# Plain attention on Trainium2: order of scores and maximum pairs per half, and sums over 512 columns

## What was changed

The half becomes: two scores, both maximum pairs, two scores, one block of sums over 512 columns. In halves 13 to 15 and in half 4 (MERGE_AT) the second pair stays behind the second two scores.

```diff
-            def av(g, half, part):
+            def av(g, half):
...
-                    pe.wait_ge(s_e, (n + 1) * HG)
-                columns = slice(part * (CH // 2), (part + 1) * (CH // 2))
+                pe.wait_ge(s_e, (n + 1) * HG)
                 for h in range(HG):
-                    ins = pe.matmul(psO[VW * h:VW * h + VH, columns], v[g % 2][:, j, h, :],
-                                    pr[n % SLOTS_P][:, h, columns], start=(j == 0 and part == 0), stop=(j == TB - 1),
-                                    skip_group_check=True)
-                if part == 1:
-                    ins.then_inc(s_av, 1)
+                    ins = pe.matmul(psO[VW * h:VW * h + VH, :], v[g % 2][:, j, h, :], pr[n % SLOTS_P][:, h, :],
+                                    start=(j == 0), stop=(j == TB - 1), skip_group_check=True)
+                ins.then_inc(s_av, 1)
...
                     next_pair(g, half, 0)
-                    earlier(g, half, 0)
+                    if half < 13 and half != MERGE_AT:
+                        next_pair(g, half, 1)
                     if half == MERGE_AT and g:
                         merge_turn(g - 1)
                     if half == 14 and g + 1 < G:
                         max_turn(g + 1)
                     two_scores(g, half, 2)
-                    next_pair(g, half, 1)
-                    earlier(g, half, 1)
+                    if half >= 13 or half == MERGE_AT:
+                        next_pair(g, half, 1)
+                    earlier(g, half)
```

More of the change, by code:

```diff
@@ L642, in two_scores @@
                             ins.then_inc(s_s, 1)
-            def av(g, half, part):
+            def av(g, half):
                 n = g * HALVES + half
                 cq, j = half // TB, half % TB
[L647 to L653, removed]
-                    pe.wait_ge(s_e, (n + 1) * HG)
-                columns = slice(part * (CH // 2), (part + 1) * (CH // 2))
-                for h in range(HG):
-                    ins = pe.matmul(psO[VW * h:VW * h + VH, columns], v[g % 2][:, j, h, :],
-                                    pr[n % SLOTS_P][:, h, columns], start=(j == 0 and part == 0), stop=(j == TB - 1),
-                                    skip_group_check=True)
-                if part == 1:
-                    ins.then_inc(s_av, 1)
+                if half == 0:
+                    pe.wait_ge(stacks.s_v, g + 1)
+                if j == 0 and n:
+                    pe.wait_ge(s_ev, g * 2 + cq)
+                pe.wait_ge(s_e, (n + 1) * HG)
+                for h in range(HG):
+                    ins = pe.matmul(psO[VW * h:VW * h + VH, :], v[g % 2][:, j, h, :], pr[n % SLOTS_P][:, h, :],
+                                    start=(j == 0), stop=(j == TB - 1), skip_group_check=True)
+                ins.then_inc(s_av, 1)
             def tops_of(g):
@@ L682, in exp_group, with earlier @@
                     two_scores(g, half, 2)
-                    next_pair(g, half, 1)
-                    earlier(g, half, 1)
-            def earlier(g, half, part):
+                    if half >= 13 or half == MERGE_AT:
+                        next_pair(g, half, 1)
+                    earlier(g, half)
+            def earlier(g, half):
                 if half:
-                    av(g, half - 1, part)
+                    av(g, half - 1)
                 elif g:
-                    av(g - 1, HALVES - 1, part)
+                    av(g - 1, HALVES - 1)
             def next_pair(g, half, n):
@@ L709, in _ @@
                 exp_group(g)
-            for part in range(2):
-                av(G - 1, HALVES - 1, part)
+            av(G - 1, HALVES - 1)
             merge_turn(G - 1)
```

## The program it belongs to

```python
qkv = jnp.einsum('bnd,ed->bne', z, W_qkv).reshape(b, n, k, 3, Dh).transpose(3, 0, 2, 1, 4)
q, kk, v = qkv[0], qkv[1], qkv[2]
scores = jnp.einsum('bhnd,bhmd->bhnm', q, kk) / sqrt(Dh)
A = softmax(scores, axis=-1)
out = jnp.einsum('bhnm,bhmd->bhnd', A, v)
```

## Baseline

| what | value |
|---|---|
| time, median of 3 (lowest to highest) | 1949.12 us (1948.93 to 1949.85) |
| the profiled execution: its time, its span | 1953.6 us, 1951.8 us |
| PE / ACT / DVE busy, share of the span | 84% / 75% / 61% |
| L734 exponentials, x1024 | 556.4 us busy; 188.0 us idle before, 186.6 of it released by PE psS L638 |
| L658 sums, 128x256 f32, x4096 | 317.4 us busy; 4.9 us idle before |
| L638 scores, x1024 on each of two operand tiles | 213.3 and 207.7 us busy |
| L607 maximum pairs, x1024 | 212.3 us busy; 31.3 us idle before |
| L753 maximum reductions, x512 | 617.7 us busy, mean 1222 ns |
| 300 to 500 us: PE, DVE, ACT busy | 195.20, 184.75, 158.17 us of 200.00; granted clock 1.00 |

### Its profile

How to read it: one execution, slowest core, us unless ns; L and a number is a source line. 1 busy time by engine, 2 the same in 40 slices (tenths; PEclk the granted TensorE clock), 3 DMA queues, 4 the chain that set the end, 5 groups by cost and what they waited for, 6 DMA issues and landing times. The chain is left out here.

```text
span 1951.8 us, 33268 instructions
## 1 busy us (share of the span) xinstructions
PE 1640.6 (84%) x12863; PEld 638.9 (33%) x12948; DVE 1185.6 (61%) x2109; ACT 1458.1 (75%) x2516; POOL 231.5 (12%) x255
## 2 busy tenths in 40 slices
PE   5489999999999999853788988888888888882994
PEld 3122222222222222232234333433333333231673
DVE  8899999999999997188254543455354433124112
ACT  4167787777887778722899999999999999991221
POOL 4400000000000000002000100010000113303454
PEclk9589999999999999966999999999999999996997
DMA  4300111000000000043111131113012212232133
GB/s 136 122 2 26 32 37 34 27 26 26 26 26 26 26 26 5 11 193 107 55 49 50 57 106 49 50 41 119 25 40 70 82 61 73 73 94 56 58 98 112
DMA packets 72078, 113.86 MB, mean 58 GB/s; under 512 B 9282, under 2 KB 58376, under 8 KB 66288
## 3 DMA queue, kind: packets, MB, share of 16 engines
q1 hardware_dynamic: 66672, 94.97, 15.5%
q0 software_dynamic: 5248, 16.75, 2.3%
HBM read 73.58 MB, written 37.95 MB: 57 GB/s over the span
## 5 line engine op out<-in xcount | busy, mean ns | idle before, releaser
L734 ACT ACTIVATE probs<-psS 128x512 f32<-128x512 f32 x1024 | 556.4, 596 | 188.0 <-PE psS L638 186.6
L753 DVE TENSOR_REDUCE max_of_halves<-psM 128x2 f32<-128x1024 f32 x512 | 617.7, 1222 | 46.7 <-PE psM L607 17.3
L1439 ACT ACTIVATE exps<-cpsS 128x1024 bf16<-128x1024 f32 x512 | 536.7, 1083 | 18.2 <-PE cpsS L1209 16.3
L1209 PE MATMUL cpsS<-rotary_stack 128*128 128x512 bf16 x965 | 288.6, 387 | 78.4 <-ACT exps L1439 73.3
L658 PE MATMUL psO<-probs,plain_v 128*9 128x256 f32 x4096 | 317.4, 382 | 4.9 <-issue 2.3
L1449 ACT ACTIVATE cprobs<-cpsS 128x1024 f32<-128x1024 f32 x256 | 276.3, 1079 | 26.2 <-PE cpsS L1196 21.8
L607 PE MATMUL psM<-plain_top 64*128 64x512 bf16 x1024 | 212.3, 395 | 31.3 <-DVE max_of_halves L753 22.7
L1192 PE MATMUL cpsS<-rotary_stack 128*128 128x512 bf16 (+3 forms) x742 | 190.0, 330 | 38.5 <-ACT cprobs L1449 36.9
L638 PE MATMUL psS<-plain_top 64*128 64x512 bf16 x1024 | 213.3, 388 | 7.4 <-issue 6.1
L638 PE MATMUL psS<-plain_rest 64*128 64x512 bf16 x1024 | 207.7, 378 | 0.0
L1209 PEld LDWEIGHTS cpsS<-rotary_stack 128*128 128x128 bf16 x1024 | 73.6, 98 | 265.4 <-ACT exps L1439 221.9
(11 more groups left out here) (264 smaller groups left out, 1601.4 us busy)
## 6 DMA issues: line engine op xcount, KB each, us to landing
rotary_stack<-q_parts SPq DMA_DIRECT2D x48, 192.0 KB
rotary_stack<-q_rot_parts SPq DMA_DIRECT2D x48, 192.0 KB
rotary_stack<-k_parts SPq DMA_DIRECT2D x48, 192.0 KB
rotary_stack<-k_rot_parts SPq DMA_DIRECT2D x48, 192.0 KB
plain_top<-q_parts SPq DMA_DIRECT2D x64, 96.0 KB
plain_top<-k_parts SPq DMA_DIRECT2D x64, 96.0 KB
tokens_taken<-sent_rows POOLq DMA_DIRECT2D x4, 1048.0 KB, 8.0
e_x<-tokens_taken SPq DMA_DIRECT2D x16, 262.0 KB, 3.8
```

The lines of the kernel that those rows point to most:

```text
L734: act.activation(pr[n % SLOTS_P][:, h, :], psS[u % RING][:, :], ACT.Exp, scale=SCALE).then_inc(s_e, 1)
L753: dve.tensor_reduce(mh[g % 2][:, :, hh, t, kh:kh + 1].rearrange("p e o -> p (e o)"), psM[n % 2][:, :, :], AX.X, ALU.max).then_inc(s_r, 1)
L1209: ins = pe.matmul(to[:, kh, :], q[:, x, y_ * P:(y_ + 1) * P], k[:, x, kh * CH:(kh + 1) * CH], start=True, stop=True)
L1439: act.activation(ex[d % EX][:, :, :], psS[n % 3][:, :, :], ACT.Exp, scale=SCALE, accum_out=den[:, at:at + 1]).then_inc(s_e, 1)
```

## A guess before measuring

TensorE's queue and the three-bank score loop bound the kernel almost equally; the change makes each half a serial loop. 256 halves at 0.14 us (some 36), plus up to 14, less hiccups: about 34 us, so 1983 us, range 1945 to 2008.

## Timing with the edit

Slower: a run takes 2.6% more time than it did.

The changed kernel takes 2002.50 us (median of 8 runs, 1999.27 to 2004.96) against 1949.51 us for the kernel before beside it: a ratio of 1.0264, 95% interval 1.0252 to 1.0276. It is slower. One slow run of the kernel before, beside the last two experiments, took 3896.55 us and is left out, and the median of the other six there is 1951.16 us.

A forecast was written before the change was run, and what follows sets the result against it.

The forecast's parts named there:

- TensorE's work shrinks: Sums of a half: one long block saves 0.15 us over two, and one switch to sums saves about 0.1 us.
- The half becomes a serial chain: Each half: scores, exponential, second scores and sums run one behind the other, 2.79 to 2.85 us against 2.66.
- The second pair in four halves of sixteen: In four halves of sixteen a maximum pair of 0.22 us also lies in the loop, up to 14 us in all.
- the mis-sized term: Steady half of the first attention: 0.14 us more in each of 256 halves, some 36 us.
- first step, scores to exponential: First part of the serial loop in a half: from scores to their exponential, 0.64 to 0.70 us.
- the step from exponential to the released score: Second part of the serial loop in a half: from exponential to second scores, 0.61 us.
- the step from scores to sums: Third part of the loop: second scores to sums, 0.79 - 0.22 = 0.57 us, as no pair stands between.
- The irregular waits of the old order: Hiccups that the kernel before already pays for, deducted from the added time, leaving about 34 us in sum.
- The way to the other side: Second scores' bank comes free earlier, TensorE keeps 0.25 us for half of the halves, near 1925 us; chance of faster 0.16.

The follow-up runs named there:

- the last two experiments: Kernel before with only both maximum pairs put together, 1988.74 us; and kernel before with one-bank maxima and four score banks, 1941.64 us.

## Review

### Why the time rose, and why the forecast was right in direction and short in size

**The main cause.** The change makes the kernel 2.64% slower (ratio 1.0264) because the new order leaves TensorE waiting for a score bank. With three banks, the second of the next two scores may be written only when the first exponential is done, 0.69 + 0.65 = 1.34 us after the first two scores started (0.69 us from the scores to their exponential, 0.65 us from there to the score that it releases; I call this the bank loop). The new order puts only the scores and two maximum pairs into that time, 0.87 us, and all the sums behind it. In the steady half TensorE stands still for 0.47 us, which is more than the 0.23 us of its own work that the change saves and the 0.04 us that it waited before, and the half goes from 2.66 to 2.86 us; the stage has 256 halves. With a fourth score bank (the maximum buffers cut to one bank each, so that half the maxima and merged sums are left out) the changed kernel went from 1999.91 to 1912.86 us, one run of each; only the number of banks differs between the two.

**TensorE's work shrinks: right, for a partly wrong reason.** The prediction put 0.15 us saved on one long block in place of two, and about 0.1 us on one switch from scores to sums. TensorE's own half did shrink: without its waits it was 2.66 - 0.04 = 2.62 us before and 2.86 - 0.47 = 2.39 us after, and 2.37 us with four banks when nothing waited. But the saving isn't in the 512 columns: the changed kernel with two adjacent blocks of 256 took 2003.13 us, the same, and the two blocks cost 0.98 us together, where two parted blocks cost 0.55 each. The saving of some 0.23 us is one switch fewer each way between scores and sums: 0.12 us for the stretch of sums, which I put on the way back to scores, and about 0.10 us on the way to the sums (0.54 us from scores to sums, where two steps of 0.22 would be 0.44).

The Trainium skill, "TensorEngine Tiling (Array Packing)", section "Key Properties", says that a change of tiling mode drains TensorE. The traces fit this: 0.22 us from start to start within scores and pairs, 0.10 us more on the way to the sums, 0.12 us more for the stretch of sums. They don't show that the drain is the reason, as the scores are bf16 and the sums f32 and no run parts the two.

**The half becomes a serial chain: right.** The forecast was that scores, exponential, second scores and sums follow one another, in 2.79 to 2.85 us a half; the trace shows 2.86. That the chain is serial was shown twice. The second pair of 0.22 us, moved behind the second two scores and so into the chain, made the half 3.08 us and the kernel 2041.01 us. And the last group, which has no pairs, still took 2.86 us a half where the kernel before took 2.44.

**The second pair in four halves of sixteen: right.** The second pair keeps its old place in halves 4 and 13 to 15 of each group, and the prediction gave up to 14 us for it. In the changed kernel half 13 of a group took 3.08 us (531.55 - 528.47), 0.22 more than the 2.86 of the halves beside it. There are 15 such halves 4, and 14 each of halves 13, 14 and 15, since the last group has no pairs and the one before it none in halves 13 to 15: 57 x 0.22 = 12.5 us. Halves 4 and 14 also hold other work, so their 0.22 us is taken over and not measured.

**The size: the mis-sized term.** The forecast was +34 us, from 0.14 us a half; measured were +53 us between the medians and +47.4 between the two traced spans (1999.2 and 1951.8). The stage, from first to last sums, grew by 49 us, 756.9 against 707.9. The mis-sized term is the steady half, which grew by 0.20 us and not 0.14: 0.06 x 256 = 15 us. It was low above all because I took the low side of the forecast range of 2.79 to 2.85 us. Its first step, scores to exponential, forecast at 0.64 to 0.70 us, was 0.69 to 0.70 in nearly all halves. Two smaller misreadings nearly cancelled. I had the step from exponential to the released score as 0.61 us. That was the start of the *first* score, which follows the sums ahead of it; the one that waits is the second, 0.65 us after the exponential. The row of the kernel before already showed it: two scores side by side were busy for 0.43 us at 503.19 where free ones take 0.39, so the second had started 0.04 us late. And the step from scores to sums, forecast at 0.57 us, took 0.54.

**The irregular waits of the old order, deducted with about 16 us: near, but only found as a remainder.** One group of 16 halves took 44.52 us before (420.46 - 375.94) and 47.44 us after (441.68 - 394.24), 2.92 us more. The last group, which the prediction counted like the others, is a case of its own: without pairs the kernel before took 2.44 us a half, so it grew by 0.42 us a half, some 5.4 us from the first to the last of its halves (43.42 against 38.04). The 49 us are then 0.20 x 240 = 48 for the other 15 groups, 12.5 for the pairs and 5.4 for the last group, less 17 for irregular waits that went. These 17 us are what is left over in this sum and not a measurement of their own. That the forecast came so near is in part luck, as it doesn't say which waits would go. Two of them can be seen: in one group of the kernel before, halves 1 and 9 took 2.83 us (470.46 - 467.63) and 2.77 us (493.93 - 491.16) where their neighbours took 2.66, and after the change they take 2.86 us like all others.

**The way to the other side** was that the bank comes free earlier than the chain says, with the kernel at 1925 us. (The 0.25 us saved in 128 halves, as the prediction has it, is 32 us, which gives 1917 us before any charge for the second pair in four halves.) It didn't with three banks. Given a fourth, it did: 1912.86 us, against 1941.64 us for the old order with four banks.

**Each move harms alone.** The kernel before with only the two pairs put together took 1988.74 us (ratio 1.0183): its queue from the second two scores to the first of the next half falls to 1.09 us against a bank loop of 1.29, and TensorE waits for 0.20 us a half; the half grew from 2.66 to 2.81 us. The kernel before with only the sums moved behind the second two scores took 2041.01 us (ratio 1.0457), more than the whole change. Once the sums are there, moving the second pair forward into the wait gives 38.5 us back. The old order balances: its starts lie 1.31 and 1.35 us apart per two scores, against bank loops of 1.35 and 1.29, and only 0.04 us of that is a wait.

The Trainium skill, "Perfetto Trace Analysis", section "Optimization Strategy", reads a gap that keeps coming back on the engine that should be full as a possible sign of too little SBUF or PSUM for the next tile. By that rule the 0.47 us before each second score points at the score banks, and the fourth bank, with its 87 us less, confirms it.

### What to carry to other kernels

With a ring of three banks and work in twos, write down what one engine has queued from each release to the next, and compare every step with the loop through the other engine: work that stands in the wrong step doesn't hide the wait, and a saving smaller than the wait that it opens is lost. Before merging two blocks for fewer switches, find out who was being hidden behind the first one. When two matmuls run side by side, read the busy time of the group and not its start alone: 0.43 or 0.86 us where 0.39 is normal says that the second one started late, and by how much. What held it is a second question: in the run with four banks such a group took 0.59 us though the exponentials for its banks were already done, right behind a maximum pair that had itself waited for VectorE.

### What the runs showed of the hardware that was not expected

- Four f32 products in four column strips cost the same as two adjacent blocks of 256 columns or as one of 512: 0.98 us to the next start, 2003.13 against 2002.50 us for the kernel. No price per instruction shows at this size.
- A lone block of 256 takes 0.55 us to the next start, and a second one right behind it adds only 0.43. Going from scores or pairs to sums costs about 0.10 us over the usual 0.22.
- Leaving out one of the two matmuls of a maximum pair, which run side by side on two row halves of the array, changed nothing where the pair lies inside the wait: 1999.91 against 2002.50 us, the steady half at 2.86 us in both. Where the pair stands in the chain it did count: half 13 of a group fell from 3.08 us (531.55 - 528.47) to 2.86 us (530.09 - 527.23), so there the lone matmul cost no time of its own.
